# Last key by tiles, the sum over heads on GpSimd, and an earlier addition into X

**Profiler page.** The page is one execution under the profiler, slowest core; times in us unless marked ns, Lnnn a source line. Parts: engine busy times, 40 slices in busy tenths (PEclk is TensorE's granted clock), DMA queues, the critical chain, the costliest instruction groups (busy, mean ns, idle before and its releaser), DMA issues. The chain is left out here.

```text
span 3702.3 us, 99474 instructions
## 1 busy us (share of the span) xinstructions
PE 2796.9 (76%) x27568; PEld 2235.8 (60%) x27569; DVE 2446.7 (66%) x8783; ACT 1804.3 (49%) x5569; POOL 1522.3 (41%) x1387
## 2 busy tenths in 40 slices
PE   5962588479999788657999982248849999978572
PEld 3742477357777677535777761147737777747562
DVE  5964721378888755546888885671158888879535
ACT  2441044267777622325777766304327777744321
POOL 2620077345555400003555550006626555536252
PEclk9975599789999899878999995559979999989665
DMA  2003044411111000201232310205534444400122
GB/s 82 1 0 109 20 142 141 121 35 36 35 36 35 21 1 0 109 0 52 70 70 70 69 42 0 55 8 143 135 89 108 103 104 104 104 8 1 35 84 73
DMA packets 213244, 226.85 MB, mean 61 GB/s; under 512 B 31235, under 2 KB 180739, under 8 KB 212452
## 3 DMA queue, kind: packets, MB, share of 16 engines
q1 hardware_dynamic: 200452, 199.44, 20.2%
q0 software_dynamic: 12672, 25.98, 2.7%
HBM read 202.77 MB, written 22.55 MB: 61 GB/s over the span
## 5 line engine op out<-in xcount | busy, mean ns | idle before, releaser
L1690 POOL TENSOR_TENSOR sx<-sx,rs 128x1028 f32<-128x1028 f32 x384 | 731.6, 1905 | 590.5 <-DVE rs L1821 590.5
L1769 ACT ACTIVATE sx<-sx,nm 128x257 f32<-128x257 f32 x1536 | 770.8, 505 | 346.4 <-DVE nm L1815 346.3
L1815 DVE CUSTOM_DVE_ANT_0 sx<-bank,rows 128x257 f32<-128x257 f32 x1024 | 392.9, 422 | 79.0 <-PE bank L1759 76.9
L247 POOL TENSOR_TENSOR rstd<-var,nhalf 128x16 f32<-128x16 f32 x24 | 69.7, 2904 | 821.3 <-DVE var L264 821.3
L1442 ACT ACTIVATE hT<-bank,B 128x128 f32<-128x128 f32 x714 | 205.3, 367 | 329.2 <-PE bank L1410 322.7
L1769 ACT ACTIVATION_READ_ACCUMULATOR sx<-sx,nm 128x1 f32 x1536 | 290.5, 189 | 0.0
L1759 PE MATMUL bank<-kT,qb 32*128 32x257 f32 x3072 | 276.6, 429 | 3.1 <-DVE nm L1815 2.9
L1831 DVE COPY pt<-bank 128x512 f32<-128x512 f32 x384 | 263.5, 686 | 4.7 <-PE bank L1710 4.6
L1710 PE MATMUL bank<-C,sx 128*128 128x128 f32 x1536 | 251.9, 287 | 3.4 <-DVE a L1864 3.4
L1468 DVE TENSOR_TENSOR yb<-bank,b2s 128x128 f32<-128x128 f32 x159 | 46.4, 292 | 306.5 <-PE bank L1423 301.4
L1722 PE MATMUL bank<-ct,W 128*128 128x257 f32 x768 | 235.5, 389 | 17.0 <-DVEq L1802 15.5
(11 more groups left out here) (394 smaller groups left out, 6361.4 us busy)
## 6 DMA issues: line engine op xcount, KB each, us to landing
ct<-in_ctxT SPq DMA_DIRECT2D x384, 128.5 KB
W<-in_L_w SPq DMA_DIRECT2D x159, 256.0 KB
rows<-rows_x SPq DMA_DIRECT2D x256, 128.5 KB
keep<-rows_keep SPq DMA_DIRECT2D x128, 128.5 KB
yg<-copy_outs SPq DMA_DIRECT2D x40, 256.0 KB
token_rows<-XN SPq DMA_DIRECT2D x24, 256.0 KB, 2.3
vl<-last_v SPq DMA_DIRECT2D x384, 2.0 KB
W<-in_L_w SPq DMA_DIRECT2D x39, 128.0 KB
```

The source lines that it names most:

```text
L1690: pool.tensor_tensor(sx[:, j, :, 0:KEYS], sx[:, j, :, 0:KEYS], rs[:, j, :].unsqueeze(2).to_broadcast([P, 4, KEYS]), ALU.mult).then_inc(p_r ...
L1769: ins = act.activation(sx[:, j, h, 0:KEYS], sx[:, j, h, 0:KEYS], ACT.Exp, bias=nm[:, j, h:h + 1], scale=-1.0, accum_out=sm[:, j, h:h + 1])
L1815: dve.tensor_tensor_reduce(sx[:, j, h, 0:KEYS], B[h][:, 0:KEYS], add, -1.0, 3.0e38, ALU.add, ALU.min, nm[:, j, h:h + 1]).then_inc(s_summed ...
```

**Starting point.**

| what | value |
|---|---|
| median of 3 runs | 3702.73 us (3700.09 to 3705.02) |
| profiled execution, and its span | 3704.23 us, 3702.3 us |
| busy share of the whole span | TensorE 76%, VectorE 66%, ScalarE 49%, GpSimd 41% |
| x2, 1930 to 2100 us: busy in 170 us | TensorE 169.28, VectorE 150.27, ScalarE 129.55, GpSimd 99.99 us |
| granted TensorE clock there | 1.00 |
| self-attention, first VectorE addition into X (L1200) shown to the next | 1361.98 to 1369.36 us |

**Computes.**

```python
# cross attention, for each batch, 16 heads of 8 channels
q, k, v = heads(norm(x) @ Wq + bq), heads(ctx @ Wk + bk), heads(ctx @ Wv + bv)
p = softmax(q @ k.T / sqrt(8) + mask, axis=-1)          # 32 x 257 for each head
x = x + merge(p @ v) @ Wo + bo
# self-attention of layer 1, 8 heads of 64 channels
p = softmax(heads(y @ Wq) @ heads(y @ Wk).T * 64 ** -0.5 + rel_bias, axis=-1)
x = x + merge(p @ heads(y @ Wv)) @ Wo + bo
```

**Change tried.** Cross attention: the last key's probabilities of a batch are spread by GpSimd into PB (one operation for each batch). Every four batches, four products with a constant put those probabilities head by head over the partitions of a bank, and four VectorE operations multiply them by the last value row VL of each batch (a column, kept on chip) and add them to oT. The sum over the four blocks of `a` is two GpSimd additions. The transpose, copy, product and DMA of the last key go. Self-attention: the addition into X stands before the wait for the exponential.

```diff
@@ self-attention of 8 heads, VectorE
                             dve.tensor_tensor(eg, eg, m.unsqueeze(2).to_broadcast([P, 8, S]), ALU.subtract).then_inc(centred.sem, 1)
+                        if ok(u):
+                            dve.wait_ge(*y_psum(u + 1))
+                            xt_ = X[:, bass.ds(u, 1), :]
+                            dve.tensor_tensor(xt_, xt_, B[1][:, 0:P].unsqueeze(1), ALU.add).then_inc(x_added.sem, 1)
+                        if ok(t):
                             dve.wait_ge(*exp_ready(t + 1))
...
-                        if ok(u):
-                            dve.wait_ge(*y_psum(u + 1))
-                            xt_ = X[:, bass.ds(u, 1), :]
-                            dve.tensor_tensor(xt_, xt_, B[1][:, 0:P].unsqueeze(1), ALU.add).then_inc(x_added.sem, 1)
@@ cross attention, SyncE
-                        sp.dma_start(vl[28:P:33, j8, :], T["last_v"][bass.ds(b, 1), :].rearrange("b (g c) -> (b g) c", g=4))\
-                            .then_inc(vl_loaded[j8].sem, 16)
@@ cross attention, GpSimd (between the query build and the multiplication by rs)
+                        b, j, tq = x - 3, (r_ - 3) % 4, (r_ - 3) % 8 // 4
+                        if ok(b):
+                            pool.wait_ge(*p_ready(b + 1))
+                            if j == 0:
+                                pool.wait_ge(*pl_psum((b // 4 if isinstance(b, int) else i * (U // 4) + (r_ - 3) // 4) - 1))
+                            pool.tensor_tensor(PB[:, tq, :, j, :], sx[:, j, :, KEYS - 1:KEYS].to_broadcast([P, 4, S]),
+                                               const("eye32").unsqueeze(1).to_broadcast([P, 4, S]), ALU.mult)\
+                                .then_inc(pb_ready.sem, 1)
+                        b, q, k = x - 6, (r_ - 6) % 2, (r_ - 6) % 4
+                        if ok(b):
+                            pool.wait_ge(*a_ready(b + 1))
+                            pool.tensor_tensor(half[:, q, :], a[:, q, 0:2 * S], a[:, q, 2 * S:4 * S], ALU.add).then_inc(half_ready.sem, 1)
+                            if k == 0:
+                                pool.wait_ge(*y_psum(b // 4 if isinstance(b, int) else i * (U // 4) + (r_ - 6) // 4))
+                            pool.wait_ge(*half_ready(b + 1))
+                            pool.tensor_tensor(oT[:, k * S:k * S + S], half[:, q, 0:S], half[:, q, S:2 * S], ALU.add).then_inc(o_ready.sem, 1)
@@ cross attention, TensorE
-                            pe.wait_ge(*pl_ready(b))
+                            pe.wait_ge(*pl_ready((x - 6) // 4 if isinstance(x, int) else i * (U // 4) + (r_ - 6) // 4))
...
-                            pe.wait_ge(*o_ready(x - 6))
+                            pe.wait_ge(*pl_ready((x - 10) // 4 + 1 if isinstance(x, int) else i * (U // 4) + (r_ - 10) // 4 + 1))
...
-                        if ok(b):
-                            pe.transpose(B[7][:, 0:P], sx[:, j].rearrange("p h k -> p (h k)")[:, 32:1056:8], ident).then_inc(pl_psum.sem, 1)
+                        if r_ % 4 == 1 and ok(x - 9):
+                            tl, tq = (x - 9) // 4 if isinstance(x, int) else i * (U // 4) + (r_ - 9) // 4, (r_ - 9) % 8 // 4
+                            pe.wait_ge(*pb_ready(4 * (tl + 1)))
...
+                            for g in range(4):
+                                ins = pe.matmul(B[7][32 * g:32 * g + 32, 0:P], const("of_head"), PB[:, tq, g].rearrange("p b s -> p (b s)"),
+                                                start=True, stop=True, tile_position=(0, 32 * g), skip_group_check=True)
+                            ins.then_inc(pl_psum.sem, 1)
...
-                            pe.matmul(B[6][:, 0:P], vl[:, j8, :], pl[:, q, :], start=True, stop=True)
@@ cross attention, VectorE
-                            dve.tensor_copy(pl[:, q, :], B[7][:, 0:P]).then_inc(pl_ready.sem, 1)
...
-                            dve.tensor_reduce(oT[:, ((r_ - 6) % 4) * S:((r_ - 6) % 4) * S + S],
-                                              a[:, q].rearrange("p (j s) -> p s j", j=4), AX.X, ALU.add)\
-                                .then_inc(o_ready.sem, 1)
...
+                            dve.wait_ge(*o_ready(b - 1))
                             dve.scalar_tensor_tensor(out=a[:, q].rearrange("p (j s) -> p j s", j=4),
...
+                        if r_ % 4 == 1 and ok(x - 9):
+                            tl = (x - 9) // 4 if isinstance(x, int) else i * (U // 4) + (r_ - 9) // 4
+                            dve.wait_ge(*pl_psum(tl + 1))
+                            dve.wait_ge(*o_ready(4 * (tl + 1)))
+                            for k in range(4):
+                                to = oT[:, k * S:(k + 1) * S]
+                                ins = dve.scalar_tensor_tensor(out=to, in0=B[7][:, k * S:(k + 1) * S], scalar=VL[:, bass.ds(tl * 4 + k, 1)],
+                                                               in1=to, op0=ALU.mult, op1=ALU.add)
+                            ins.then_inc(pl_ready.sem, 1)
```

More of the change, by code:

```diff
@@ L50 @@
 CONSTS = {"ident": 128, "group": 4, "head": 4, "later": 32, "rev": 24, "upto": 128,
-          "ones": 128, "mask4": 128, "diag512": 512, "multiples": 32, "spare": 32, "block_no": 128}
+          "ones": 128, "eye32": 32, "of_head": 32, "multiples": 32, "spare": 32, "block_no": 128}
 CAT = {}
@@ L60 @@
 DMA_SIGNALS = ["loaded", "ctx_loaded", "row_loaded", "w_loaded", "w_loaded0", "w_loaded1", "ct_loaded0", "ct_loaded1", "ct_loaded2",
-               "ct_loaded3", "stored", "stored0", "stored1", "stored2", "stored3"] + [f"vl_loaded{j}" for j in range(8)] + \
+               "ct_loaded3", "stored", "stored0", "stored1", "stored2", "stored3"] + \
               ["rows_kept", "w2_loaded"]
@@ L69 @@
            "kv_psum", "k_psum", "k_ready", "v_ready", "s_summed", "exp_done", "pT_psum", "a_ready",
-           "o_ready", "pl_psum", "pl_ready", "pT2_psum", "pT2_ready",
+           "o_ready", "s_half", "pb_ready", "pl_psum", "pl_ready", "pT2_psum", "pT2_ready",
            "up_psum", "gelu_ready", "down_psum", "copied", "logits", "stage_ready",
@@ L1592, in xattn @@
                 vs = sb2("vs", [P, 8, 2 * P])
-                vl = sb2("vl", [P, 8, P])
-                clast, vlm = sb2("clast", [P, NB]), sb2("vlm", [P, 4 * 160])
+                clast, VL = sb2("clast", [P, NB]), sb2("VL", [P, NB])
+                PB = sb2("PB", [P, 2, 4, 4, S])
+                bor = sb2("bor", [P, P])
                 sx = sb2("sx", [P, 4, 4, 264])
                 nm, sm, rs = sb2("nm", [P, 4, 4]), sb2("sm", [P, 4, 4]), sb2("rs", [P, 4, 4])
-                pt, pl = sb2("pt", [P, 2, 2, 4 * P]), sb2("pl", [P, 2, P])
+                pt = sb2("pt", [P, 2, 2, 4 * P])
                 a = sb2("a", [P, 2, P])
                 oT = sb2("oT", [P, P])
+                half = sb2("half", [P, 2, 2 * S])
+                half_ready = sig("s_half", NB)
                 maskq = sb2("maskq", [P, KEYS])
@@ L1603, in xattn @@
                 loads = [sig(f"ct_loaded{j}", per_load * N // 4) for j in range(4)]
-                vl_loaded = [sig(f"vl_loaded{j}", N // 8) for j in range(8)]
                 q_built, k_psum, kv_psum, k_ready, v_ready = (sig(n, N) for n in ("q_built", "k_psum", "kv_psum", "k_ready", "v_ready"))
@@ L1608, in xattn @@
                 pT_psum, pT_ready, pT2_psum, pT2_ready = (sig(n, N) for n in ("pT_psum", "pT_ready", "pT2_psum", "pT2_ready"))
-                pl_psum, pl_ready = sig("pl_psum", N), sig("pl_ready", N)
+                pb_ready = sig("pb_ready", N)
+                pl_psum, pl_ready = sig("pl_psum", TILES), sig("pl_ready", TILES)
                 av_psum, a_ready, o_ready = (sig(n, N) for n in ("av_psum", "a_ready", "o_ready"))
@@ L1613, in xattn @@
                 last_loaded, last_psum, last_ready = sig("w_loaded", 1), sig("a_done", 1), sig("b_done", 1)
-                vl_zeroed, last_stored = sig("c_done", 1), sig("w_loaded0", 1)
                 DEPTH = 7
@@ L1648, in load @@
                                 .then_inc(loads[j].sem, 16)
-                    def load_last(b, j8):
-                        sp.wait_ge(*av_psum(b - 7))
-                        sp.dma_start(vl[28:P:33, j8, :], T["last_v"][bass.ds(b, 1), :].rearrange("b (g c) -> (b g) c", g=4))\
-                            .then_inc(vl_loaded[j8].sem, 16)
[L1656 to L1665, removed]
+                    for x in range(8):
                         load(x, x, x % 4)
-                        load_last(x, x)
                     with sp.Fori(1, N // U) as i:
@@ L1670, in _ @@
                             load(0, i * U + r_, r_ % 4)
-                            load_last(i * U + r_, r_)
                 @block.gpsimd
                 def _(pool):
-                    pool.memset(vl[:], 0.0).then_inc(vl_zeroed.sem, 1)
                     def stages(x, r_, i, ok):
@@ L1697, in _ @@
                     pe.wait_ge(*last_loaded(1))
-                    pe.matmul(B[7][:, 0:P], clast[:], w(name + "_v"), start=True, stop=True)
```

(42 more changed lines are left out.)

**Effect.** New time over old: 0.9736, so faster.

The changed kernel takes 3607.6 us (median of 8 runs, 3604.81 to 3609.35); the kernel before took 3703.9 us in the same comparison (8 runs, 3697.35 to 3714.75). The ratio is 0.9736, 95% interval 0.9724 to 0.9748: 96 us faster. The profiled execution of after took 3613.42 us, its span 3611.6 us.

A forecast was written before the change was run, and what follows sets the result against it. Both changed stages were taken as bound by rings of waits between engines, not by one full engine. From 3703 us, 45 for the self-attention and 84 for the cross attentions came off: about 3573 us, range 3515 to 3630.

The forecast's parts named there:

- 45 us for the self-attention: 8-head self-attention: the addition into X about 1.5 us earlier frees the k projection's bank, 1.4 us on each of 32 tiles.
- 84 us for the cross attentions: Three cross attentions: mean batch falls from 3.75 to about 3.53 us, 0.22 us saved on 384 batches.
- a ring of waits rather than by one full engine: Self-attention and cross attentions: each stage is limited by engines waiting on one another, though TensorE is almost always busy in the latter.
- the ring: Cross attentions: ScalarE's exponentials, the reciprocal and the first reduction wait on each other in about 3.3 us, unchanged by the edit.
- The undisturbed batch, 3.3 or 3.4 us: Cross attentions: a batch that need not wait for GpSimd's last sum falls to 3.3 or 3.4 us.
- The forecast's mean of 3.53 us: Cross attentions: expected mean batch, with undisturbed batches at 3.3 or 3.4 us and every fourth one ending later.
- the 3.75 of the one read: Cross attentions before the change: batch time taken from the timeline, 3.75 us, as the base for the saving.
- The fourth batch, 0.6 to 0.9 us longer: Cross attentions: every fourth batch waits for GpSimd's last sum before four VectorE operations and ends 0.6 to 0.9 us later.
- GpSimd inside its time: Cross attentions: GpSimd's 2.30 us a batch become 3.3 with hand-overs, still inside 3.75, since it idled 1.50 us.
- copy and reduction, 0.66 us together: Cross attentions: each batch loses the copy L1848 and reduction L1857 on VectorE, 0.66 us together.

**Why the prediction was right in direction and too high in gain.**

The prediction was 3573 us, from 45 us for the self-attention and 84 us for the cross attentions; measured were 3607.6 us, a gain of 96 us instead of 129.

**The main cause.** The 96 us come from two gains and one loss. The addition into X ahead of the wait for the exponential lets TensorE begin the next k projection 1.45 us earlier in each tile of the steady part: 40 us in the trace, and with that part alone the kernel took 3658.1 us where the kernel before took 3705.1. Handling the last key once in four batches takes a transpose, a product and a copy out of every batch: with the sum over heads put back on VectorE the kernel took 3572.7 us, and its cross attentions were 1437.0 - 1351.1 = 86 us shorter than before. The sum on GpSimd then loses 35 us again, 3607.6 against 3572.7 us: VectorE, which works in order, waits 0.2 to 0.32 us for GpSimd's last sum in every fourth batch, ahead of the reciprocal that everything behind it needs. The loss lies in that batch: it takes 4.29 us in the mean with the sum on GpSimd and 3.96 us with it on VectorE, 32 us on 96 tiles. When the wait was taken off VectorE by a tile of its own for the last key, with GpSimd's work unchanged, the fourth batch came down to 3.95 us; the kernel took 3589.8 us, only 18 us less, because the batch behind it became 0.16 us longer. That run also gave TensorE a second product and the wait for GpSimd's sum; which of them costs this is open.

**What bound the cross attentions before: not shown.** The prediction began with both stages bound by a ring of waits rather than by one full engine. For the cross attentions after the change the runs bear it out. Before, a batch took 3.77 us, more than the ring's 3.41, and TensorE was busy 169.28 of 170 us in x2, where it is busy 92.81 of 100 us after. These shares speak for TensorE's work as the limit before, until the last key's products went; no run tested it, nor the transpose, the product and the copy one by one.

**The self-attention, 45 us: right.** The mechanism holds (bank 1 free 1.5 us earlier on 32 tiles): 7.36 us a tile became 5.91. Only the steady tiles gained, 28 steps of 1.45 us, and the stage lost 40.4 us.

**The undisturbed batch, 3.3 or 3.4 us: the mis-sized term.** The prediction took the ring of ScalarE's exponentials, reciprocal and first reduction at about 3.3 us, without a row for it, and did not name the copy on ScalarE that stands between the exponentials. The ring was the right limit, though whether it closes over the exponentials alone or also over TensorE's product with the values, which waits for the same copy, was not separated. ScalarE's copy shortened by 0.213 us made a batch 0.156 us shorter in the mean and an undisturbed one 0.18 us (3586.0 to 3521.9 us), whereas 0.32 us less work on GpSimd left the undisturbed batches at 3.46 us. But its length is 3.41 us in the trace of x1: 0.35 from reciprocal to reduction, 0.47 to the first exponential, 2.56 to the end of the last, 0.03 to the next reciprocal; the mean undisturbed batch is 3.46. With the four operations taken out the mean batch was 3.45 us (3528.8 us in all). Most of this could be read before the change: in x1 a first reduction began at 1100.13 us and the sum of its batch's last exponential was read by 1103.16 us, which is the same 0.47 + 2.56 us. The forecast's mean of 3.53 us was built on some 3.35; the measured mean is 3.64, and 0.11 us more on 384 batches is 42 us. The batch before was 3.77 us in the mean and not the 3.75 of the one read, which gives 8 us back; so the cross attentions gained 51 us instead of 84.

**The fourth batch, 0.6 to 0.9 us longer: right.** It took 4.29 us where the others took 3.46. Without the four operations and their wait the kernel was 79 us faster, 0.82 us for each of 96 tiles.

**GpSimd inside its time: right as a sum, incomplete as a judgement.** Its work was put at 3.3 us with hand-overs and measured 3.28. That it still fits did not make the move worth its wait. The prediction counted copy and reduction, 0.66 us together, as time that VectorE loses, without asking which of it the ring would notice. The reduction back on VectorE filled idle time: VectorE was busy 185.04 of 200 us instead of 170.51, and the undisturbed batches took 3.44 us instead of 3.46.

The Trainium skill, in "GPSIMD Engine Reference", 4.1 Engine selection, advises VectorE for elementwise additions and calls GpSimd about 2 times slower with two inputs. Here the sum over four blocks took one VectorE reduction of 0.37 us or two GpSimd additions of 0.318 + 0.251 = 0.569 us, 1.5 times as long; these are not the same operation, but the direction agrees. The loss came from the wait, though: GpSimd's 3.28 us of work fitted into the batch.

**What to carry to other kernels.**

When a batch is paced by a ring of waits through engines that work in order, ask whether the ring notices the work that is to be moved. Here the reduction taken off VectorE gained nothing, because VectorE had idle time inside the ring, and its result, needed back on VectorE, added a wait: 35 us. Look for the operation that stands last in a stage and frees a bank: moving it into a wait that the same engine has anyway gained 1.45 us a tile for an operation of 0.25 us. When work is collected over several batches, count the step in which it is done by itself: of the wait and the work here, 0.93 to 1.05 us, 0.82 us came onto the ring.

**What the hardware showed that I had not expected.**

GpSimd's operations are long for their size: 251 ns for 32 columns, 318 for 64, 399 to 407 for 128, and 1904 for 1028; by the last two about 1.67 ns a column and 0.19 us for each operation, an estimate from these rows.

VectorE's four operations of 32 columns took 0.73 us together and 245 ns each, where one of 128 columns with the same kind of inputs took 0.35. The Trainium skill ("VectorE: DVE Perf Modes", The TRN2 errata) says that operations that read SBUF pay a fixed cost for each instruction, so that many small tiles pay it each. The rows agree: these operations read one input from SBUF and one from PSUM, and four of 32 columns together took twice as long as one of 128.

The addition into X took 289 ns in its new place and 249 ns at the end of the stage. It now starts after a wait, and before it followed directly on another VectorE operation. The kernel before has one exception, the last addition, which started after a wait of 2.90 us: it took 289 ns too. What makes the 40 ns was not tested further.
